# Linear attention with a gated feed-forward: where the second tile's attention and the feed-forward keys stand in a group

**Profiler page.** How to read it: one execution, slowest core, us unless ns; L and a number is a source line. 1 busy time by engine, 2 the same in 40 slices (tenths; PEclk the granted TensorE clock), 3 DMA queues, 4 the chain that set the end, 5 groups by cost and what they waited for, 6 DMA issues and landing times.

```text
span 174.8 us, 7583 instructions; the slowest of 8 cores (171.8 to 174.8 us)
## 1 busy us (share of the span) xinstructions
PE 162.5 (93%) x3260; PEld 145.4 (83%) x3260; DVE 140.8 (81%) x381; ACT 123.4 (71%) x301; POOL 32.3 (19%) x38
## 2 busy tenths in 40 slices
PE   5689987898999999999999999999999999999892
PEld 5579876787899889988998899878998999767691
DVE  5557577798986998899889988898799976889863
ACT  8627999697469957897589866974699479724350
POOL 5104122301060105110421023100601040100200
PEclk9978999999999999999999999999999999999999
DMA  4791000001000000030003000300010001001011
GB/s 132 195 273 60 4 6 4 2 13 55 4 0 4 4 4 6 0 124 4 4 2 124 4 4 0 118 11 0 4 56 11 6 0 41 28 4 57 3 56 67
DMA packets 6849, 6.52 MB, mean 37 GB/s; under 512 B 928, under 2 KB 6816, under 8 KB 6816
## 3 DMA queue, kind: packets, MB, share of 16 engines
q1 hardware_dynamic: 6816, 6.03, 11.7%
HBM read 3.93 MB, written 2.10 MB: 35 GB/s over the span
## 4 chain that ended last, share of the span: by engine, by line
PE 73%; issue 9%; DVE 8%; DMA 5%; POOL 3%; SPq 1%; POOLq 0%; ACT 0%
PE bank L995 20%; PE bank L1004 12%; PE bank_scores L1109 6%; PE bank_y L1145 6%; PE bank_y L1133 5%; DMA w_nat<-in_L_attn_W_v_dram 5%; PE bank_kv L1081 4%; PE bank_y L1004 4%; PE bank L1174 3%; POOL rstd L336 2%; PE bank L1034 2%; PE bank L1064 1%; PE bank_kv L1087 1%; PE bank L1155 1%; DVE stats L646 1%
## 5 line engine op out<-in xcount | busy, mean ns | idle before, releaser
L443 ACT ACTIVATE v_pair<-bank 32x128 f32<-32x128 f32 x128 | 35.0, 274 | 2.9
L343 POOL TENSOR_TENSOR q_par<-phi_q,par_mask 128x1024 f32<-128x1024 f32 x8 | 15.1, 1894 | 66.6 <-DVE phi_q L683 66.6
L336 POOL TENSOR_TENSOR rstd<-ve,minus_half 128x2 f32<-128x2 f32 x15 | 12.6, 843 | 48.4 <-DVE ve L655 48.3
L436 ACT ACTIVATE v_state<-bank 32x512 f32<-32x512 f32 (+3 forms) x32 | 16.1, 576 | 0.1
L995 PE MATMUL bank<-xT_hi,w_hi 128*128 128x256 f32 x64 | 14.8, 314 | 0.6 <-DVE xT_lo L675 0.6
L1109 PE MATMUL bank_scores<-q_par,phi_k 32*32 32x64 f32 x1024 | 13.9, 222 | 0.1
L1109 PEld LDWEIGHTS bank_scores<-q_par,phi_k 32*32 32x32 f32 x1024 | 11.2, 103 | 2.8 <-issue 1.8
L995 PE MATMUL bank<-xT_lo,w_hi 128*128 128x256 f32 x64 | 13.4, 293 | 0.0
L693 DVE TENSOR_TENSOR probs<-bank_scores,causal 128x512 f32<-128x512 f32 x16 | 11.0, 689 | 3.0 <-PE bank_scores L1109 3.0
L995 PE MATMUL bank<-xT_hi,w_lo 128*128 128x256 f32 x64 | 13.3, 291 | 0.0
L995 PEld LDWEIGHTS bank<-xT_hi,w_hi 128*128 128x128 f32 x64 | 10.2, 198 | 2.7 <-issue 1.3
(11 more groups left out here) (195 smaller groups left out, 442.8 us busy)
## 6 DMA issues: line engine op xcount, KB each, us to landing
x_sb<-in_L_attn_x_dram SPq DMA_DIRECT2D x8, 256.0 KB, 4.7
out_dram<-out_sb SPq DMA_DIRECT2D x7, 256.0 KB, 2.2
w_nat<-in_L_attn_W_q_dram SPq DMA_DIRECT2D x1, 256.0 KB, 3.5
w_nat<-in_L_attn_W_k_dram SPq DMA_DIRECT2D x1, 256.0 KB, 7.0
w_nat<-in_L_attn_W_v_dram SPq DMA_DIRECT2D x1, 256.0 KB, 7.9
w_nat<-in_L_attn_W_o_dram SPq DMA_DIRECT2D x1, 256.0 KB, 8.5
w_nat<-in_L_ffn_W_r_dram SPq DMA_DIRECT2D x1, 256.0 KB, 8.7
w_nat<-in_L_ffn_W_k_dram SPq DMA_DIRECT2D x1, 256.0 KB, 8.9
```

The lines of the kernel that those rows point to most:

```text
L336: g.tensor_tensor(out[:, :], ve[:, :], minus_half[:, :], ALU.pow).then_inc(signal, 1)
L343: g.tensor_tensor(q_par[:, m % 2].rearrange("p b g r q -> p (b g) r q"), phi_q[:, :, :].rearrange("p b (g q) -> p (b g) q", q=CHUNK).unsqu ...
L436: a.activation(v_state[rows, m % 2, :, c, :, 0:DH], heads[rows], ACT.Copy).then_inc(v_ready, 1)
L443: a.activation(v_pair[key_rows(slot, c), m % 2, c].rearrange("p t b r s w -> p (t b) r s w")[:, :, :, slot, 0:DH], pairs[c * CHUNK:(c + 1) ...
```

**Starting point.**

| what | number |
|---|---|
| time, median of 3 | 176.02 us (175.7 to 188.91) |
| the profiled execution's own time | 176.85 us |
| its span (slowest core; all cores 171.8 to 174.8) | 174.8 us |
| TensorE busy | 162.5 us (93%) |
| VectorE busy | 140.8 us (81%) |
| ScalarE busy | 123.4 us (71%) |
| GpSimd busy | 32.3 us (19%) |
| granted TensorE clock of this core | 0.99 |
| a group, from one start of the keys' projection to the next (85.54 to 103.88 us) | 18.3 us |
| TensorE's largest waits for VectorE: yn, once; xn, three times | 1.1 us; 1.1 us |

**Computes.**

```python
# chunked linear attention, 16 heads of 16; phi = elu + 1
q, k, v = x @ W_q.T, x @ W_k.T, x @ W_v.T          # x already layer-normed
S_prefix, z_prefix = exclusive_cumsum_over_chunks(phi_k^T v), (sum of phi_k)
attn  = einsum(phi_q, phi_k) * tril                # inside a chunk
denom = clip(z_inter + z_intra, 1e-6)
y = (phi_q @ S_prefix + attn @ v) / denom
x = x + y @ W_o.T
# feed-forward on the second layer norm
xr = mu_r * x + (1 - mu_r) * x_prev;  xk = mu_k * x + (1 - mu_k) * x_prev
out = x + sigmoid(xr @ W_r) * (square(relu(xk @ W_k)) @ W_v)
```

**Patch.** TensorE: both tiles' attention stands directly behind the queries; the second tile's sums go to `bank_kv`, beside the state sums, and its wait for `yn` is dropped. `ffn_keys` comes next and adjoins keys, values and `ffn_gate`. The transposes of yn stand behind `ffn_gate`, the output projection behind the first scores, and the transposes of x2 behind the second scores. That leaves four float32r blocks a group in place of six. VectorE: `time_shift`, both mixes and `rest_xk` of i-2 move to the start of group i; `residual`, `rest_xr`, `mask_scores`, `keep_state` are put elsewhere in the group. ScalarE: `round_xk` stands behind the raw queries, `round_act` behind the raw keys, and the first two value copies ahead of `round_y`. No arithmetic is added or removed.

```diff
--- before.py
+++ after.py
@@ -175,8 +175,9 @@
         last_r = [bank[0][:, 0:D], bank[2][:, 0:D]]
         last_fo = [bank[1][:, 0:D], bank_scores[:, 0, 0:D]]
 
-        ps_y = [b[:, 0:HEADS * VW].rearrange("p (g w) -> p g w", w=VW)
-                for b in [bank_y] * (TILES * MACROS - 1) + [bank_kv]]
+        KVW = KB * CHUNKS * VW
+        ps_y = [bank_y[:, 0:HEADS * VW].rearrange("p (g w) -> p g w", w=VW),
+                bank_kv[:, KVW:KVW + HEADS * VW].rearrange("p (g w) -> p g w", w=VW)]
         ps_kv = bank_kv[:, 0:KB * CHUNKS * VW].rearrange("p (b n) -> p b n", b=KB)
 
 
@@ -423,7 +424,7 @@
                         ps_ktok.rearrange("p t (g r d) -> p (t g) r d", r=2, d=DH)[:, :, par],
                         ACT.Copy).then_inc(k_par_ready, 1)
 
-            def values_for_state(m):
+            def values_for_state(m, chunks):
 
                 act.wait_ge(pe_v, m + 1)
                 if m < 2:
@@ -431,7 +432,7 @@
                 else:
                     act.wait_ge(pe_y, 2 * (m - 1))
                 heads = ps_v.rearrange("p t (h d) -> p t h d", d=DH)
-                for c in range(CHUNKS):
+                for c in chunks:
                     rows = slice(0, (c + 1) * CHUNK)
                     a.activation(v_state[rows, m % 2, :, c, :, 0:DH], heads[rows], ACT.Copy).then_inc(v_ready, 1)
 
@@ -556,20 +557,24 @@
             weights_hi((WK, WV))
             for i in range(MACROS):
                 raw(i, ps_q, q_relu, q_exp, pe_q, phi_q_ready, q_raw_ready)
+                if 2 <= i <= LAST:
+                    round_xk(i - 2)
                 if i == 1:
                     clear_values(1)
                     round_f()
                 if i >= 2:
+                    round_xr(i - 2)
                     relu_keys(i - 2)
                     square(i - 2)
-                    round_xr(i - 2)
-                    round_act(i - 2)
                 raw(i, ps_k, k_relu, k_exp, pe_k, phi_k_ready, k_raw_ready)
                 if i == 0:
                     weights_hi(LATE)
+                if i >= 2:
+                    round_act(i - 2)
+                values_for_state(i, (0, 1))
                 if i >= 1:
                     round_y(i - 1)
-                values_for_state(i)
+                values_for_state(i, (2, 3))
                 keys_by_token(i)
                 if i >= 2:
                     half_sigmoid(i - 2)
@@ -580,8 +585,6 @@
                 if i >= 1:
                     keep_x2T(i - 1)
                 values_for_pairs(i, (3,))
-                if 1 <= i <= SPLIT:
-                    round_xk(i - 1)
             round_y_last(0)
             round_y_last(1)
             relu_keys(LAST - 1)
@@ -713,13 +716,13 @@
 
                 n = TILES * m + t
                 dve.wait_ge(pe_y, n + 1)
-                v.tensor_scalar(den[:, t], ps_y[n][:, :, DH], DEN_MIN, None, ALU.max).then_inc(den_ready, 1)
+                v.tensor_scalar(den[:, t], ps_y[t][:, :, DH], DEN_MIN, None, ALU.max).then_inc(den_ready, 1)
                 dve.wait_ge(den_ready, n + 1)
                 v.reciprocal(rden[:, t], den[:, t]).then_inc(rden_ready, 1)
                 dve.wait_ge(rden_ready, n + 1)
                 if m >= 1:
                     dve.wait_ge(pe_yT, m)
-                v.tensor_tensor(yn[:, t], ps_y[n][:, :, 0:DH],
+                v.tensor_tensor(yn[:, t], ps_y[t][:, :, 0:DH],
                                 rden[:, t].unsqueeze(2).to_broadcast([P, HEADS, DH]),
                                 ALU.mult).then_inc(yn_ready, 1)
 
@@ -896,58 +899,55 @@
                 if i == 0:
                     sort_w_o()
                     ones_columns(0)
+                if i >= 2:
+                    time_shift(i - 2)
+                    mix(i - 2, mu_k_sb, xk, xk_hi_ready, xk_ready)
+                    mix(i - 2, mu_r_sb, xr, xr_hi_ready, xr_ready)
                 if i >= 1:
                     normalise(i - 1, 0)
                 if i >= 2:
-                    mix(i - 2, mu_r_sb, xr, xr_hi_ready, xr_ready)
+                    rest_xk(i - 2)
                 feature_map(i, q_exp, q_relu, phi_q, q_raw_ready, (q_par_ready,), phi_q_ready)
                 if i >= 1:
                     normalise(i - 1, 1)
+                if i >= 2:
+                    rest_xr(i - 2)
                 if i + 1 < MACROS:
                     statistics1(i + 1)
                 if i == 1:
                     ones_columns(1)
-                if i >= 2:
-                    rest_xr(i - 2)
                 feature_map(i, k_exp, k_relu, phi_k, k_raw_ready, (pe_ktok,), phi_k_ready)
                 if i == 0:
                     weights_lo((WO,))
+                if i >= 3:
+                    residual(i - 3)
                 if i >= 1:
                     rest_y(i - 1)
                 if i + 1 < MACROS:
                     normal1(i + 1)
                 if i == 1:
                     rest_f()
+                mask_scores(i, 0)
                 if i >= 2:
                     rest_act(i - 2)
-                if i >= 3:
-                    residual(i - 3)
                 if i >= 1:
                     residual1(i - 1)
                     statistics2(i - 1)
-                mask_scores(i, 0)
+                keep_state(i, 0)
                 if i >= 1:
                     normal2(i - 1)
-                keep_state(i, 0)
                 if i == 0:
                     mask_scores(0, 1)
                 if i + 1 < MACROS:
                     rest_x(i + 1)
                 if i >= 2:
                     gate(i - 2)
-                if i == LAST:
-                    mask_scores(LAST, 1)
-                    keep_state(LAST, 1)
                 if i >= 1:
-                    time_shift(i - 1)
-                if i == LAST:
-                    normalise(LAST, 0)
-                if i >= 1:
-                    mix(i - 1, mu_k_sb, xk, xk_hi_ready, xk_ready)
-                if 0 < i < LAST:
                     mask_scores(i, 1)
-                if 1 <= i <= SPLIT:
-                    rest_xk(i - 1)
+            keep_state(LAST, 1)
+            time_shift(LAST - 1)
+            normalise(LAST, 0)
+            mix(LAST - 1, mu_k_sb, xk, xk_hi_ready, xk_ready)
             normalise(LAST, 1)
             rest_y_last(0)
             mix(LAST - 1, mu_r_sb, xr, xr_hi_ready, xr_ready)
@@ -1120,8 +1120,6 @@
                     pe.wait_ge(v_ready, COPIES * (m + 1))
                     if m >= 1:
                         pe.wait_ge(x2_ready, m)
-                elif m < LAST:
-                    pe.wait_ge(yn_ready, n)
                 else:
                     pe.wait_ge(state_ready, n + 1)
                 for half in range(2):
@@ -1130,7 +1128,7 @@
                             for par in range(2):
                                 c, g = 2 * half + low, half * PAIRS + SLOTS * blk
                                 rows = slice((2 * low + par) * CHUNK, (2 * low + par + 1) * CHUNK)
-                                mm(ps_y[n][rows, g:g + SLOTS], probs[:, t, c % 2, c // 2, blk, par],
+                                mm(ps_y[t][rows, g:g + SLOTS], probs[:, t, c % 2, c // 2, blk, par],
                                    v_pair[:, m % 2, c, t, blk, par],
                                    start=half == 0 and blk == 0, stop=False, skip_group_check=True)
                 pe.wait_ge(state_ready, n + 1)
@@ -1142,7 +1140,7 @@
                                 continue
                             prefix = state[:, (n - 1) % STATES, blk, CHUNKS - 1] if c == 0 else \
                                 state[:, n % STATES, blk, c - 1]
-                            last = mm(ps_y[n][2 * low * CHUNK:2 * (low + 1) * CHUNK, g:g + SLOTS],
+                            last = mm(ps_y[t][2 * low * CHUNK:2 * (low + 1) * CHUNK, g:g + SLOTS],
                                       q_par[:, m % 2, blk, t * CHUNKS + c].rearrange("p r q -> p (r q)"),
                                       prefix, start=False, stop=True, skip_group_check=True)
                 last.then_inc(pe_y, 1)
@@ -1282,10 +1280,9 @@
                 queries(i)
                 if i >= 1:
                     attend(i - 1, 0)
+                    attend(i - 1, 1)
                 if i >= 2:
                     ffn_keys(i - 2)
-                if i >= 1:
-                    attend(i - 1, 1)
                 if i == 0:
                     pe.wait_ge(w_ready, WK + 1)
                 keys(i)
@@ -1293,20 +1290,20 @@
                     turn_weights(LATE)
                     pe.wait_ge(w_ready, WV + 1)
                 values(i)
-                if i >= 1:
-                    turn_y(i - 1)
                 if i >= 2:
                     ffn_gate(i - 2)
                 elif i == 0:
                     pe.wait_ge(k_raw_ready, 2 * (i + 1))
                     keep_warm(ps_k)
+                if i >= 1:
+                    turn_y(i - 1)
                 turn_keys(i)
-                if i >= 1:
-                    project_out(i - 1)
                 if i == 0:
```

(4 more changed lines are left out.)

**Forecast.** TensorE, busy 93%, sets the pace before; afterwards a 19.4 us loop through VectorE's xk_lo would. Five periods cost 5.3 us, the first late ffn_keys 0.6, the yn wait returns about 1.1: about +4.6, so 180.6 us, range 177.5 to 183.0.

**Outcome.** Change in run time: +2.8%.

The kernel took 181.12 us (median of 4 executions) against 176.15 us for the kernel before (median of 4): it is slower by 5 us. The ratio is 1.0285, with a 95% interval of 1.0253 to 1.0318. One execution on either side was slow, 191.29 us (two cores at a granted clock of 0.84) and 188.91 us; the medians in this text count such executions and the ratios leave them out.

A forecast was written before the change was run, and what follows sets the result against it.

The forecast's parts named there:

- The loop: ffn_keys through keys, values, ffn_gate, transposes of yn, then VectorE to xk_lo and back: 7.1 + 12.3 = 19.4 us, 1.1 us above today's group.
- The 2.6 us that VectorE was to idle: VectorE's idle time within each 19.4 us period, waiting for the key projection and for yT_hi.
- The wait at the feed-forward keys: TensorE would stand some 0.8 us ahead of ffn_keys in each group, waiting for xk_lo.
- each merger: Two adjoining float32r blocks on TensorE take 2.95 us, one alone 1.62 us, so joining them gives 0.2 to 0.3 us.
- The gain without the loop: Saved TensorE switches plus the dropped yn wait would alone give 173 us; 173.5 us if xk_lo is ready in time.
- the opposite outcome: VectorE's waits prove shorter, xk_lo is ready when the attentions end, saved switches count in full: 173.5 us; no separate chance given.
- Its sum of 1.7 us: Saving from merged float32r blocks on TensorE over six groups, at 0.2 to 0.3 us for each merger.
- The bookkeeping of the ends: Terms outside the steady periods: first group's late ffn_keys costs 0.6 us, yn wait gives back about 1.1, tail keeps its order.
- a net of 4.6 us: Total time added: five periods cost 5.3 us, the first late ffn_keys 0.6, less about 1.1 from the yn wait.
- the dropped wait for yn: The second tile's attention no longer waits for yn on TensorE, which gives back about 1.1 us, once.
- the first late feed-forward keys: ffn_keys of the first group starts late on TensorE, costing 0.6 us more.
- The tail: The end of the kernel, said to keep its order, with no time added or saved.

**Why the prediction was right, and where its steps missed.**

**The main cause.** The change is slower because the feed-forward chain (time shift, both mixes, rest of xk) moved to the start of VectorE's group, while TensorE needs its last product, `xk_lo`, for the feed-forward key product 4 us into the group. This closes a loop: feed-forward keys, keys, values, gate, transposes of yn (7.13 us up to `yT_lo`), then VectorE's unbroken stretch from `yT_lo` to `xk_lo` (12.14 us). It lasts 19.3 us, and the group had taken 18.35 us; TensorE stands 0.5 us a group waiting for `xk_lo`. VectorE has no more operations than before; it idles inside the group, 1.58 us of it waiting for ScalarE's `yT_hi`, and then is late. The longer groups make up the 5 us (181.12 against 176.15 us). With the rest of xk put ahead of the first tile's normalise, which shortens the loop by 0.54 us with the same operations, groups fell to 18.8 us and the kernel to 177.22 us. With the chain moved in the kernel before, TensorE's order unchanged, groups took 20.2 us and the kernel 189.49 us. So of the 0.97 us a group, half or a little more went with the loop's surplus; the rest is TensorE's own new order, which takes 18.8 us without the wait.

**The loop, foreseen at 19.4 us a group: right.** Both of its parts were right within 0.2 us: 7.1 foreseen and 7.13 measured to `yT_lo`, 12.3 and 12.14 to the end of `xk_lo`. They came from adding the old pitches in the new order. The sum foresaw 1.05 us more in each of five groups; it was 0.98 us in four of them, and 1.7 us in the last for another reason (below). The 2.6 us that VectorE was to idle inside the loop were 1.58 us, because `xr_lo` took 1.77 us where 0.69 us were reckoned; with `xr_lo` put earlier it idled 1.11 + 1.60 us, and the group and the time (one execution, 181.08 us) stayed.

**The wait at the feed-forward keys, foreseen at 0.8 us: 0.5 us measured.** The prediction shows no working for the 0.8 us; a loop of 19.4 us less a group of 18.3 us that the merged blocks make shorter would be 1.3 us or more. The step that was off is the time of TensorE's own work in a group. I took each merger to save 0.2 to 0.3 us, but from the start of the feed-forward keys to the end of the gate, both mergers together, TensorE took 5.86 us where its blocks had taken 6.08 us: 0.22 us for the two. The rest of the new order gave back more than that, so TensorE reached the wait later. While the loop sets the group, this changes nothing in the time.

**The gain without the loop, 173 to 173.5 us: wrong.** The prediction priced the opposite outcome as if the saved switches would count in full once `xk_lo` came in time. (Its sum of 1.7 us is six times one merger, though it takes two blocks out of each group.) With the rest of xk ahead of the normalise `xk_lo` came just in time, and the kernel took 177.22 us. The mergers are real (feed-forward keys and keys take 2.93 us where they took 3.14 us), but the transposes of yn and of the keys now adjoin, ahead of the scores, and take 0.97 us in place of 0.70 us, the output projection waits 0.19 us for `yT_lo`, and the state sums behind the transposes of x2 take 0.94 us in place of 0.84 us. Which of these the order alone causes was tested for the transposes only: with the transposes of yn put back ahead of the gate product, in addition, groups took 18.5 us and the kernel 176.37 us, level with before.

**The bookkeeping of the ends: near in sum, partly by luck.** The prediction had a net of 4.6 us. On core 0, whose granted clock was 1.0 in both profiles, from the first attention to the last were 127.5 us before and 133.3 us after, 5.8 us more. The first interval gave 0.5 us back, not the 1.1 us foreseen from the dropped wait for yn, because the transposes of x2 there wait 1.1 us for `xn` (0.5 us at most before). The second grew by 0.67 us, as foreseen for the first late feed-forward keys (0.6 us). The last full interval grew by 1.7 us, more than the loop's 1.0: the attention of the last group stands 1.18 us in issue, 0.40 us before. By the program's order it needs ScalarE's last value copies, and these stand behind the late transposes of x2, so I take them for the cause; no run tests it. The tail came out 0.5 us shorter. The prediction had left the tail unchanged and had not seen the extra 0.7 us: errors of 0.6 and 0.7 us one way and 0.5 us the other.

**What the other runs add.** The second tile's sums in the state sums' bank are not free either. With the chain put back to the end of VectorE's group in the changed kernel, the wait for `xk_lo` went, but the second attention then waited 0.8 us in each group for the state's eviction, and the kernel took 183.08 us. With only the second attention moved in the kernel before, ahead of the feed-forward keys and into the shared bank, it took 177.18 us: the merger saved 0.2 us a group, and a later start of ScalarE's work and idle time in issue took more than that.

**What to carry to other kernels.**

When two engines work in fixed orders, price a reordering by its loops: take the operation that will wait, follow its result through every engine back to the same operation in the next group, and add the old pitches in the new order. A busy share of 81% hides this, since an engine with a tenth of a group to spare (here 16.2 us busy of 18.3) can still be the one that everything waits for, once its idle time sits in the wrong place. Putting work side by side to save switches removes the cover that one engine's work gave to another's; look for what stood in the gap. And test a suspect from the profile's chain before believing it: the chain named an operation of 1.77 us that cost nothing.

**What the runs showed of the hardware that was not expected.**

**A VectorE operation of two and a half times its length.** `xr_lo`, a tensor_tensor with both inputs in SBUF, takes 0.69 us in most groups of the kernel before and 1.77 us in the kernel after, in every group. It starts while GpSimd's `q_par`, also a tensor_tensor, is running (104.47 to 106.37 us), and ends 0.53 us behind it:

```profile
104.47 1.90 POOL L344 TENSOR_TENSOR q_par<-phi_q,par_mask 128x1024 f32<-128x1024 f32 x1 [7.62 <-DVE phi_q L686]
108.14 1.20 POOL L337 TENSOR_TENSOR rstd<-ve,minus_half 128x2 f32<-128x2 f32 x1 [1.78 <-DVE ve L658]
```

Started ahead of `q_par`, it took 0.68 us. The other way round, GpSimd's `rstd` takes 1.20 us here, begun just behind VectorE's `phi_k` (108.09 us, 0.69 us long), and 0.69 us where no such operation runs beside it. The normalise that runs beside `q_par`, and reads its sums from PSUM, keeps its length (0.42 us). The Trainium skill, page "SBUF — State Buffer", section "Who interferes with whom", says that a VectorE instruction with two SBUF inputs contends with a GpSimd instruction that reads SBUF, and that the order of issue decides which of them blocks. The trace agrees in both directions: the second to start is the one that takes longer. `xr_lo` ends 0.53 us behind `q_par`, a little less than its own 0.69 us.

**Transposes are dearer ahead of small matmuls.** Four float32 transposes take 0.35 us to the start of a float32r block and 0.53 us to the start of the 32x32 scores. The Trainium skill, page "TensorEngine Tiling (Array Packing)", section "Key Properties", says that changing the tiling mode drains TensorE; the 0.18 us agree with that, but no run here takes the drain apart from the rest.
